# Ternary feed-forward of a decoder: a new order of the work on four engines, with one PSUM bank less for its output

**Trace summary.** How to read it: one execution, slowest core, us unless ns; L and a number is a source line. 1 busy time by engine, 2 the same in 40 slices (tenths; PEclk the granted TensorE clock), 3 DMA queues, 4 the chain that set the end, 5 groups by cost and what they waited for, 6 DMA issues and landing times. The chain is left out here.

```text
span 2050.9 us, 40203 instructions; the slowest of 8 cores (2044.3 to 2050.9 us)
## 1 busy us (share of the span) xinstructions
PE 1744.5 (85%) x12352; PEld 977.1 (48%) x12352; DVE 1110.6 (54%) x2419; ACT 806.7 (39%) x1665; POOL 615.9 (30%) x1325
## 2 busy tenths in 40 slices
PE   7999968888846776767999999999999999986874
PEld 3444434443323332424556556655655565554642
DVE  0543556667646664435655655665665566533126
ACT  1111116756646664423344444444443444433011
POOL 1201201110124443145434445544445554420000
PEclk9999999998878888888999999999999999987987
DMA  8000005110000000112122112112211211105700
GB/s 233 21 21 1 0 21 195 42 32 32 17 20 1 1 1 1 58 27 47 36 47 48 34 37 48 41 37 45 48 37 34 48 40 27 35 12 168 207 0 11
DMA packets 142943, 92.78 MB, mean 45 GB/s; under 512 B 110224, under 2 KB 119568, under 8 KB 141456
## 3 DMA queue, kind: packets, MB, share of 16 engines
q1 hardware_dynamic: 141008, 80.50, 15.3%
q10 hardware_dynamic: 1728, 9.71, 1.6%
HBM read 80.75 MB, written 8.91 MB: 44 GB/s over the span
## 5 line engine op out<-in xcount | busy, mean ns | idle before, releaser
L1420 PE MATMUL bank<-da_x_t,da_value_weights 128*128 128x512 f32 x512 | 260.7, 629 | 2.7 <-DVE da_conv L1966 2.7
L1405 PE MATMUL bank<-da_x_t,da_key_weights 128*128 128x512 f32 x512 | 252.7, 619 | 5.1 <-DVE da_conv_q L2040 2.6
L1892 POOL TENSOR_TENSOR da_outer_product<-da_blocks_inv,da_blocks_in 128x126 f32<-128x126 f32 (+22 forms) x496 | 174.9, 353 | 184.2 <-DMA da_blocks_in<-da_grams 115.4
L1896 POOL TENSOR_TENSOR da_blocks_inv<-da_blocks_inv,da_outer_product 128x126 f32<-128x126 f32 (+22 forms) x496 | 184.4, 372 | 75.1 <-POOL da_outer_product L1892 6.1
L1966 DVE SCALAR_TENSOR_TENSOR da_conv<-bank,da_taps,da_conv 128x511 f32<-128x511 f32 (+2 forms) x192 | 143.3, 746 | 22.0 <-ACT da_conv L1694 8.3
L1973 DVE SCALAR_TENSOR_TENSOR da_conv<-bank,da_taps,da_conv 128x511 f32<-128x511 f32 (+2 forms) x192 | 140.5, 745 | 14.0 <-DVE da_conv L1973 0.9
L1405 PEld LDWEIGHTS bank<-da_x_t,da_key_weights 128*128 128x128 f32 x512 | 89.0, 192 | 84.4 <-issue 80.5
L1865 POOL TENSOR_TENSOR da_roots<-da_eps_sums,columns 128x8 f32<-128x8 f32 x32 | 52.5, 1642 | 246.1 <-DVE da_eps_sums L1995 246.1
L1420 PEld LDWEIGHTS bank<-da_x_t,da_value_weights 128*128 128x128 f32 x512 | 87.3, 192 | 70.0 <-issue 61.1
L542 ACT ACTIVATE xa_probs<-bank,xa_neg_max 128x512 f32<-128x512 f32 x128 | 87.1, 685 | 77.6 <-DVE xa_neg_max L626 74.8
L2059 DVE SCALAR_TENSOR_TENSOR da_state<-da_state,da_decay_end,bank 128x128 f32<-128x128 f32 x192 | 57.8, 342 | 109.5 <-PE bank L1530 109.5
(11 more groups left out here) (352 smaller groups left out, 3468.7 us busy)
## 6 DMA issues: line engine op xcount, KB each, us to landing
da_key_weights<-qkvz_dram SPq DMA_DIRECT2D x16, 512.0 KB, 4.0
da_value_weights<-qkvz_dram SPq DMA_DIRECT2D x16, 512.0 KB, 4.1
da_blocks_in<-da_grams SPq DMA_DIRECT2D x32, 256.0 KB, 4.2
raw<-gate_t_dram ACTq DMA_DIRECT2D x4, 1408.0 KB, 15.2
x_tok<-x_dram SPq DMA_DIRECT2D x1, 4096.0 KB, 28.5
xa_ctx_tok<-ctx_dram SPq DMA_DIRECT2D x16, 256.0 KB, 2.9
xa_ctx_t<-ctx_tiles_dram SPq DMA_DIRECT2D x16, 256.0 KB, 2.7
da_grams<-x_tok SPq DMA_DIRECT2D x128, 32.0 KB, 1.6
```

Source lines behind the costliest of these rows:

```text
L1405: mm = pe.matmul(project_bank[s][:, :], key_weights[h % 2][:, K, c, :], x_t[:, c, b, :], start=c == 0, stop=c == KT - 1)
L1420: mm = pe.matmul(project_bank[s][:, :], value_weights[h % 2][:, V, c, :], x_t[:, c, b, :], start=c == 0, stop=c == KT - 1)
L1892: pool.tensor_tensor(product, blocks_inv[:, below, j:j + 1].to_broadcast(shape), blocks_in[:, j:j + 1, 0:j].to_broadcast(shape), ALU.mult) \
L1896: pool.tensor_tensor(blocks_inv[:, below, 0:j], blocks_inv[:, below, 0:j], product, ALU.subtract) \
```

**Timings so far.**

| what | us |
|---|---|
| time, three runs | 2051.16, 2153.36, 2257.01 |
| the profiled execution's own time | 2052.49 |
| span of the profiled core | 2050.9 |
| spans of the eight cores | 2044.3 to 2050.9 |
| ternary feed-forward in the trace | about 593 to 822 |
| TensorE, VectorE, ScalarE, GpSimd busy in 700 to 725 | 18.31, 16.56, 15.81, 10.71 |
| granted clock of TensorE in 625 to 650, 650 to 675, 675 to 700, 700 to 725 | 1.00, 0.86, 0.86, 0.93 |

**Reference program.**

```python
def rms_norm(x, g):
    var = jnp.mean(x * x, axis=-1, keepdims=True)
    return x * jax.lax.rsqrt(var + EPS) * g
def activation_quant(x):
    scale = 127.0 / jnp.clip(jnp.max(jnp.abs(x), axis=-1, keepdims=True), 1e-05, None)
    return jnp.clip(jnp.round(x * scale), -128, 127) / scale
def bit_linear(x, w, g):      # w to -1, 0, 1 times its mean magnitude
    return activation_quant(rms_norm(x, g)) @ weight_quant(w).T
y = bit_linear(x, gate_w, gate_norm_w)          # 512 -> 2 x 1408
gate, up = jnp.split(y, 2, axis=-1)
h = gate * jax.nn.sigmoid(gate) * up
return bit_linear(h, down_w, down_norm_w)       # 1408 -> 512
...
x = _layernorm(x + _L0_ffn_ref(x, ...), axis=-1)
```

**Change tried.** The order in each slot changes on all four engines. GpSimd and ScalarE round the input of tile n+1 in slot n, where it was tile n+2. TensorE turns the rounded product of tile n-1 at the end of slot n, where it turned that of tile n-2 early in the slot. VectorE computes the product's scales before it gates the first chunk, and copies the turned product first of all. The input is turned in bank 7, and the down projection has bank 6 alone, where it had banks 6 and 7 in turn. The operations and their sizes stay.

```diff
 # GpSimd
-            for t in range(2):
-                quantised_input(t)
+            quantised_input(0)
...
+                if has(n + 1):
+                    quantised_input(n + 1)
                 if has(n):
                     weighted(n, 0)
-                if has(n + 2):
-                    quantised_input(n + 2)
 # TensorE
-                    mm = pe.transpose(psum[5][:, D // 2:D].bitcast(BF16)[:, c * P:(c + 1) * P],
+                    mm = pe.transpose(psum[7][:, 0:D // 2].bitcast(BF16)[:, c * P:(c + 1) * P],
...
-                pe.wait_ge(*sums_did.now(t - 2, "res"))
+                pe.wait_ge(*sums_did.now(t - 1, "res"))
...
-                    mm = pe.matmul(psum[6 + t % 2][:, :], hq_t[t % 2][:, c, :], down_w[:, c * D:(c + 1) * D],
+                    mm = pe.matmul(psum[6][:, :], hq_t[t % 2][:, c, :], down_w[:, c * D:(c + 1) * D],
...
                 if has(n):
                     gate_and_up(n, 0)
-                if has(n - 2):
-                    turn_product(n - 2)
-                if has(n):
                     gate_and_up(n, 1)
                 if has(n - 2):
                     down(n - 2)
+                if has(n):
+                    gate_and_up(n, 2)
                 if has(n + 1):
                     turn_input(n + 1)
-                if has(n):
-                    gate_and_up(n, 2)
+                if has(n - 1):
+                    turn_product(n - 1)
 # ScalarE
-            for t in range(2):
-                round_input(t)
+            round_input(0)
...
+                if has(n):
+                    silu_gate(n, 1)
+                if has(n + 1):
+                    round_input(n + 1)
                 if has(n - 1):
                     round_product(n - 1)
+                    quantised_product(n - 1)
                 if has(n):
-                    silu_gate(n, 1)
-                if has(n + 2):
-                    round_input(n + 2)
-                if has(n - 1):
-                    quantised_product(n - 1)
+                    silu_gate(n, 2)
                 if has(n + 1):
                     turned_input(n + 1)
-                if has(n):
-                    silu_gate(n, 2)
 # VectorE (scaled_input no longer takes the maximum; input_maximum does)
+                if has(n - 2):
+                    turned_product(n - 2)
                 if has(n + 2):
                     scaled_input(n + 2)
                 if has(n - 1):
                     maximum(n - 1)
+                    product_scales(n - 1)
                 if has(n):
                     gated_product(n, 0)
-                if has(n - 1):
-                    product_scales(n - 1)
+                    gated_product(n, 1)
                 if has(n - 2):
-                    turned_product(n - 2)
+                    sums(n - 2)
+                if has(n + 2):
+                    input_maximum(n + 2)
                 if has(n):
-                    gated_product(n, 1)
+                    gated_product(n, 2)
                 if has(n + 2):
                     input_scales(n + 2)
-                if has(n - 2):
-                    sums(n - 2)
-                if has(n):
-                    gated_product(n, 2)
```

More of the change, by code:

```diff
@@ L935, in turned_input @@
                 act.wait_ge(*gate_did.now(t - 2, f"k{K - 1}"))
-                act.activation(xq_t[t % 2][:, :, :], psum[5][:, D // 2:D].bitcast(BF16).rearrange("p (c n) -> p c n", n=P),
+                act.activation(xq_t[t % 2][:, :, :], psum[7][:, 0:D // 2].bitcast(BF16).rearrange("p (c n) -> p c n", n=P),
                                ACT.Copy).then_inc(*xcopy_did.step("did"))
@@ L1009, in scaled_input, with input_maximum @@
                     .then_inc(*xn_did.step("xn"))
+            def input_maximum(t):
                 dve.wait_ge(*xn_did.now(t, "xn"))
@@ L1053, in sums @@
                 dve.wait_ge(*down_did.now(t, "down"))
-                dve.scalar_tensor_tensor(x_tok[:, t, :], psum[6 + t % 2][:, :], col(t, F2), x_tok[:, t, :], ALU.mult, ALU.add) \
+                dve.scalar_tensor_tensor(x_tok[:, t, :], psum[6][:, :], col(t, F2), x_tok[:, t, :], ALU.mult, ALU.add) \
                     .then_inc(*sums_did.step("res"))
@@ L1067, in _ @@
                 scaled_input(t)
+                input_maximum(t)
                 input_scales(t)
             for n in range(0, TILES + 3):
+                if has(n - 2):
+                    turned_product(n - 2)
                 if has(n + 2):
```

**Outcome.** The kernel after takes 2003.2 us in the median (2002.2 to 2005.0, 4 runs). Executions in which the cores of one die ran at a lower clock are left out of every ratio and time here.

A forecast was written before the change was run, and what follows sets the result against it. A ring of waits between engines, not any engine, was taken to bound the feed-forward. 15 slots saving about 2.0 us each (30 us) and some 3 us in the last tiles take 2051 to 2018 us, between 2006 and 2040.

The forecast's parts named there:

- No engine bounds the stage, a ring of waits does: Feed-forward: the ring of waits between engines sets the slot of 12.56 us; ScalarE's groups take 8.7 us a tile.
- 2.2, 1.65 and 3.0 us a slot: Feed-forward waits: product's rounding for scales 2.2, input's rounding for fresh scales 1.65, TensorE for the turned product 3.0.
- The slot of 10.4 to 11 us: Feed-forward after the change: 8.7 us of ScalarE plus about 1.7 us waiting, 10.4, to 11 with handovers and normalising.
- 8.7 us of work for ScalarE: ScalarE in the feed-forward: its groups sum to 139.9 us, 8.7 us a tile, which remain in the new ring.
- 1.7 us of waiting for TensorE's second chunk: New ring: the second chunk's silu awaits two TensorE chunks, 1.9 us each at full clock, behind the turned input.
- allowance for handovers and normalising: New feed-forward slot: handovers and the normalising every fourth slot raise it from 10.4 to as much as 11 us.
- The saving used: Feed-forward: 15 slots each save about 2.0 us, about 30 us in all.
- The product's scales wait because they stand behind the gated chunk: VectorE's order: product's rounding waits 34.8 / 16 = 2.2 us for scales behind a gated chunk; scales now come first.
- The input's scales are a slot old: VectorE's order: input's rounding waited 26.4 / 16 = 1.65 us for scales just computed; now they are a slot old.
- The copy first, so the wait goes and the clock holds: Down projection: TensorE's 3.0 us wait should go, and its 11 matmuls, up to 4.85 us at half clock, speed up.
- The stage's end: Last feed-forward tiles: some 3 us saved, since the half-speed down projection no longer stands before the last turning.
- The other side: TensorE at half clock: 15.5 us a slot, 3 more than now, 2098 us; chance 0.05 for slower by over 2%.

**Why the prediction was right in direction and too small.**

The forecast was 2018 us, between 2006 and 2040, from 2051; the time is 2003.2 us.

**Main cause.** The feed-forward works through a slot per tile of 128 tokens, and a slot went from 12.56 to 9.45 us. Over 15 slots that is 46.7 of the 48 us. The slot was held by two rings of waits of almost the same length, and the change opened both at once. One, the scale ring, runs from the maximum of the gated product through its scales and both roundings on ScalarE to the next gating. The other, the turn ring, runs from the same maximum through VectorE's copy of the turned product, the down projection and the third chunk on TensorE. Each part of the change alone leaves the other ring closed:

| kernel | slot on the profiled core, us | slot, mean of eight cores | time, us |
|---|---|---|---|
| before | 12.56 | 12.60 | 2051 |
| only TensorE's new order, its banks and the earlier copy of the turned product | 12.35 | 12.19 | 2044.5 |
| only the new order of scales and roundings | 12.19 | 12.37 | 2049 |
| both, as after the change | 9.45 | 9.36 | 2003.2 |

Neither part gains more than 0.5% alone.

**"No engine bounds the stage, a ring of waits does": right in kind.** But the forecast named pieces of both rings with what each wait cost, 2.2, 1.65 and 3.0 us a slot. It did not say that they lie on parallel paths, of which the longer alone counts. Its own sum escaped this by working out the new ring from scratch.

**The slot of 10.4 to 11 us: the step that failed.** It measured 9.45. The forecast took 8.7 us of work for ScalarE, by adding recorded durations, and 1.7 us of waiting for TensorE's second chunk, and with an allowance for handovers and normalising its sum used 10.56 us, 2.0 below the old slot. The trace after has a slot without normalising of 9.32 us, with 1.43 us of waiting, so the serial work was 7.89 us. The work was thus 0.8 us too high and the wait 0.3 us.

Two things lie between 8.7 and 7.89. The 8.7 us held the normalising already, 0.38 us a tile in the mean, and the forecast allowed for it a second time. And recorded durations overlap: the silu that starts at 689.51 lasts 0.69 us, while the next operation starts 0.59 us later; over the whole slot the durations add up to 8.40 us. The Trainium skill, page "ScalarE: Activation LUTs", section "What ACT_TABLE_LOAD costs", states that back-to-back activations overlap by about 93 ns; the 0.10 us here agrees.

The wait was of another make than forecast: 0.66 us before the second silu, 0.39 before the first, both for TensorE, and 0.38 before the squares for VectorE's gating. The normalising lengthens two slots in four, by 0.3 and 0.5 us (9.59 and 9.79 us against 9.32 by the down projection's starts), so the 0.16 us allowed in the 10.56 were about right. The saving used was 2.0 us a slot and the measured one 3.1, which over 15 slots is 16.7 us missed.

**"The product's scales wait because they stand behind the gated chunk": not what removed the wait.** With VectorE's scales put back behind the first gating, and all else as after, the ratio to the kernel before was 0.975, the slot 9.41 us and ScalarE's wait for these scales 4.9 us in all. After the change it is 3.6, and before it was 34.8. What fills ScalarE's time instead are the second silu and the input's rounding, which now stand ahead of the product's rounding: in the trace after, the scales are there at 690.0 and the rounding starts at 690.8. With the input's rounding behind it again, and the input's maximum ahead of the scales on VectorE, the wait was 11.8 us.

**"The input's scales are a slot old": right, as part of a bundle.** With the input's maximum, scales and rounding put back, two tiles ahead, the slot was 10.25 us and the single time 2011.7 us, so the bundle carries 0.8 us a slot. About 0.5 of it is the product's rounding waiting again (11.8 us where it was 3.6, over 16 tiles) and 0.3 the input's (13.6 where it was 8.7), by the waits of ScalarE. The second silu's new place was not tried alone; how the rest of the scale ring's gain divides stays open.

**"The copy first, so the wait goes and the clock holds": right.** The down projection takes 2.54 us, was up to 4.85, and the granted clock reads 1.00 from 625 to 750 us. What the clock alone was worth is shown by unused matmuls in TensorE's wait: the kernel before came to 11.99 us a slot and some 2042 us, which is 0.57 us a slot. In the kernel with only the new scales and roundings they gave 12.19 to 11.46 us (12.37 to 11.40 in the mean of eight cores). So the clock is about a fifth of the 3.1 us in the kernel before. The scale ring stood at 12 us behind it: ScalarE still waited 34.8 us for scales.

**The stage's end.** The forecast had 3 us. The mean of eight cores is 2.4 us (19.4 to 17.0), and the profiled core has 5.3 us (20.2 to 14.9). On that core the last down projection ran at full clock, 2.53 us where it took 4.22; on the other seven it still took 4.2 to 4.9 us after the change, so the 5.3 us are no gain to count on. The later stages gave 1.8 us back in the mean of eight cores and 5 us on the profiled one, which no step of the forecast foresaw and no run here explains.

**The other side.** The forecast's way to a slower kernel, half clock on a ring of TensorE's work, did not occur. TensorE's gaps after the change are at most about a microsecond in a normal slot. Its price, 15.5 us a slot and 2098 us, stood without working, and it counts 16 slots where the saving counts 15.

**The single bank of the down projection** cost nothing that shows: TensorE's waits after name no sum of VectorE ahead of it. That the input is turned in a bank of its own was not isolated. The Trainium skill, page "PSUM — Partial Sum Buffer", section "PSUM bank collisions raise a hardware error", says that two engines, TensorE and ScalarE among them, must not access one bank in the same partitions at the same time. No run here shows it, but in the new order TensorE turns the product, partly in bank 5, while ScalarE copies the turned input, which was in bank 5 before.

**What to carry to other kernels.**

When a pipelined loop is held by waits, follow each closed ring once around and write its length beside the others. The gain of removing a wait ends at the next longest ring, and a reordering that opens two rings of 12 us at once can bring 2.3% where each half brings less than 0.5%. To forecast the new slot, count from start to start in a timeline, not by summing durations, and keep the operations of every fourth slot apart. A wait that disappears does not show which exchange removed it: look for what now fills the idle time on the engine that waited. Read a slot on all eight cores: with only the new scales and roundings it was 12.19 us on the profiled core and up to 12.55 on others, a spread as large as what either half of the change gained.

**What was not expected of the hardware.**

Recorded gaps did not fix the clock of what followed. Ahead of the down projection in the kernel before, a gap of 3.02 us was followed once by 4.00 us of matmuls and once by 2.53:

```profile
664.53 4.00 PE L903 MATMUL bank<-w_tern,tf_hq_t 128*128 128x512 bf16 x11 [3.02 <-DVE tf_hq_t L1048]
...
677.35 2.53 PE L903 MATMUL bank<-w_tern,tf_hq_t 128*128 128x512 bf16 x11 [3.02 <-DVE tf_hq_t L1048]
```

In the kernel with only the new scales and roundings, one gap of 2.08 us was followed by 2.53 us of matmuls and another by 4.22. With 1.67 us of unused matmuls in that kernel's wait, the gaps ahead of the down projection were 0.2 to 1.4 us, and the granted clock was 1.00 throughout 625 to 775 us. So work whose result nobody reads made both kernels about 0.6% faster: the kernel before (ratio 0.9943), and the one with only the new scales and roundings (0.9975 to 0.9914).
